# Two heads of attention side by side on TensorE's rows, in float32r parts

## The diff under test

Queries and keys are split into two float32r parts (high and low) instead of three bf16 parts. A head then takes 48 rows of stacked products (50 in the turned scores, with two rows for the maximum), and the two heads of a pair stand at partitions 0 and 64 of the same tile, so that their matmuls use different rows of the array. A score unit is now half a block row of both heads in one of two double banks, and one reduction of VectorE takes the maxima of both heads. The turned scores of both heads are issued together, first the half without the diagonal block, then the half with it. Casts and subtractions of the split are halved in number. The other users of the score ring take one of the two double banks each and use half of it.

```diff
-        self.qst, self.kst = sb("qst", [99, 2 * NS, 2, S], BF16), sb("kst", [99, 2 * NS, 2, S], BF16)
+        self.qst, self.kst = sb("qst", [128, NS, 2, S], F32R), sb("kst", [128, NS, 2, S], F32R)
...
-        self.pt = sb("pt", [128, 2, 3, 2, 512], BF16)
+        self.pt = sb("pt", [128, 2, 2, 2, 512], F32R)
...
-        self.mp = sb("mp", [16, 2, 3, 128], BF16)
+        self.mp = sb("mp", [16, 2, 2, 128], F32R)
...
                 yield from (("project", 0, i), ("project", 0, i + 1))
-                for c in range(2):
-                    yield from (("cast", 0, i, c), ("cast", 0, i + 1, c), ("rest", 0, i, c), ("rest", 0, i + 1, c))
+                yield from (("cast", 0, i), ("cast", 0, i + 1), ("rest", 0, i), ("rest", 0, i + 1))
...
                 self.s_unit[item] = z
                 z += 1
             if item[0] == "step" and item[1]:
-                z += 4
+                z += 2
                 self.s_unit["scores", *item[1]] = z - 1
             if item[0] in ("weight", "turn", "latent", "values", "oturn", "r_turn"):
                 self.unit[item] = len(self.unit)
             if item[0] == "step" and item[2]:
                 p, kb = item[2]
-                for hh in (1, 0):
-                    for qh in range(2):
+                for qh in self.halves(kb):
+                    for hh in (1, 0):
                         self.unit["T", p, kb, hh, qh] = len(self.unit)
 
     def projection(self, b, i):
...
+    def halves(self, kb):
+
+        return (1 - kb // 4, kb // 4)
...
-                qd, kd = self.qst[:, 2 * s:2 * s + 2], self.kst[:, 2 * s:2 * s + 2]
-                for c, (r0, r1) in enumerate(((0, 3), (3, 5), (5, 6))):
-                    for r in range(r0, r1):
-                        e.dma_start(qd[16 * r:16 * r + 16], src[0, h:h + 2, c].rearrange("h d v t -> d h v t")).then_inc(done, 16)
-                for r0, n in ((0, 3), (48, 2), (80, 1)):
-                    e.dma_start(kd[r0:r0 + 16 * n], src[1, h:h + 2, 0:n].rearrange("h c d v t -> (c d) h v t")).then_inc(done, 16)
+                qd, kd = self.qst[:, s].bitcast(F32), self.kst[:, s].bitcast(F32)
+                for hh in range(2):
+                    r = 64 * hh
+                    for dst, of, c0, c1 in ((qd[r:r + 32], 0, 0, 2), (qd[r + 32:r + 48], 0, 0, 1),
+                                            (kd[r:r + 16], 1, 0, 1), (kd[r + 16:r + 48], 1, 0, 2)):
+                        e.dma_start(dst, src[of, h + hh, c0:c1].rearrange("c d v t -> (c d) v t")).then_inc(done, 16)
             if kind == "msend":
...
-        def scores(n, o, u, z):
-            s = n % (2 * NS)
-            w.wait_ge(*self.stacked[n // 2 % NS].at(144 * (n // 2 // NS + 1)))
-            w.wait_ge(*self.s_read.at(z - 3))
+        ring = [ps[:, 1024 * i:1024 * i + 1024] for i in range(2)]
+
+        def scores(p, o, u, z):
+            s = p % NS
+            w.wait_ge(*self.stacked[s].at(128 * (p // NS + 1)))
+            w.wait_ge(*self.s_read.at(z - 1))
+            done = [None, None]
             for col, t, key, ln, side in self.score_pieces(o):
                 if col // 512 == u:
-                    ins = e.matmul(bank[z % 4][:, col - 512 * u:col - 512 * u + ln], self.qst[0:96, s, side, 128 * t:128 * t + 128],
-                                   self.kst[0:96, s, 1 - side, key:key + ln], start=True, stop=True)
-            ins.then_inc(self.s_filled.sem, 1)
-
-        def turned(p, kb, hh, qh):
-            s, a = (2 * p + hh) % (2 * NS), self.unit["T", p, kb, hh, qh]
-            w.wait_ge(*self.m_rows[p % NS].at(64 * (p // NS + 1)))
-            w.wait_ge(*self.taken.at(a - 2))
+                    for hh in range(2):
+                        r, c = 64 * hh, 512 * hh + col - 512 * u
+                        done[hh] = e.matmul(ring[z % 2][:, c:c + ln], self.qst[r:r + 48, s, side, 128 * t:128 * t + 128],
+                                            self.kst[r:r + 48, s, 1 - side, key:key + ln], start=True, stop=True)
+            for hh in range(2):
+                done[hh].then_inc(self.s_filled.sem, 1)
+
+        def turned(p, kb, qh):
+            s, a = p % NS, self.unit["T", p, kb, 1, qh]
+            w.wait_ge(*self.m_rows[s].at(64 * (p // NS + 1)))
+            w.wait_ge(*self.taken.at(a - 1))
+            done = [None, None]
             for q0, ln, side in self.turned_pieces(kb, qh):
-                ins = e.matmul(turns[a % 3][:, q0 - 512 * qh:q0 - 512 * qh + ln], self.kst[0:99, s, side, 128 * kb:128 * kb + 128],
-                               self.qst[0:99, s, 1 - side, q0:q0 + ln], start=True, stop=True)
-            if qh == kb // 4:
-                w.wait_ge(*self.shifted.at(2 * p + 2 - hh))
-                ins = e.transpose(turns[a % 3][:, 128 * (kb % 4):128 * (kb % 4) + 128], self.Sd[:, (2 * p + hh) % 4, kb, :], self.ident[:])
-            ins.then_inc(self.filled.sem, 1)
+                for hh in (1, 0):
+                    r, c = 64 * hh, q0 - 512 * qh
+                    done[hh] = e.matmul(turns[(a + 1 - hh) % 3][:, c:c + ln], self.kst[r:r + 50, s, side, 128 * kb:128 * kb + 128],
+                                        self.qst[r:r + 50, s, 1 - side, q0:q0 + ln], start=True, stop=True)
+            for hh in (1, 0):
+                if qh == kb // 4:
+                    w.wait_ge(*self.shifted.at(2 * p + 2 - hh))
+                    done[hh] = e.transpose(turns[(a + 1 - hh) % 3][:, 128 * (kb % 4):128 * (kb % 4) + 128], self.Sd[:, (2 * p + hh) % 4, kb, :], self.ident[:])
+                done[hh].then_inc(self.filled.sem, 1)
         z = 0
         for item in self.plan:
...
-                of = bank[z % 4]
+                w.wait_ge(*self.s_read.at(z - 1))
+                of = ring[z % 2][:, 0:512]
...
             if kind == "step":
                 score, turn = at
-                for hh in range(2):
-                    for u in range(2):
-                        if score:
-                            scores(2 * score[0] + hh, score[1], u, z)
-                            z += 1
-                        if turn:
-                            turned(*turn, 1 - hh, u)
+                for u in range(2):
+                    if score:
+                        scores(*score, u, z)
+                        z += 1
+                    if turn:
+                        turned(*turn, self.halves(turn[1])[u])
             if kind == "W":
...
-                b, i, c = at
+                b, i = at
                 j = 8 * b + i
-                w.wait_ge(*(self.part_lo.at(self.part_at(b, i, 0) + 1) if c else self.s_taken("project", b, i)))
-                w.wait_ge(*self.parts_out[j % 2].at(96 * (j // 2)))
-                e.activation(self.pt[:, j % 2, c], self.qs[:, i % 2], ACT.Copy).then_inc(self.part_hi.sem, 1)
+                w.wait_ge(*self.s_taken("project", b, i))
+                w.wait_ge(*self.parts_out[j % 2].at(64 * (j // 2)))
+                e.activation(self.pt[:, j % 2, 0], self.qs[:, i % 2], ACT.Copy).then_inc(self.part_hi.sem, 1)
...
-                    i = self.p_slot(p, kb, hh)
-                    w.wait_ge(*self.weighed.at(i // 2 - 1))
-                    for qh in range(2):
-                        a = self.unit["T", p, kb, hh, qh]
-                        w.wait_ge(*self.filled.at(a + 1))
+                w.wait_ge(*self.weighed.at(8 * p + kb - 1))
+                for qh in self.halves(kb):
+                    for hh in (1, 0):
+                        i, a = self.p_slot(p, kb, hh), self.unit["T", p, kb, hh, qh]
+                        w.wait_ge(*self.filled.at(a + 1 if qh == kb // 4 else self.unit["T", p, kb, 0, qh] + 1))
                         e.activation(self.P[:, i % NP, 512 * qh:512 * qh + 512], turns[a % 3], ACT.Exp).then_inc(self.taken.sem, 1)
...
             if kind == "step" and at[0]:
                 p, o = at[0]
-                for hh in range(2):
-                    for u in range(2):
-                        of = bank[z % 4].rearrange("p (b k) -> p b k", k=128)
-                        z += 1
-                        w.wait_ge(*self.s_filled.at(z))
-                        if o == self.DIAG:
+                for u in range(2):
+                    of = ring[z % 2].rearrange("p (h b k) -> p h b k", h=2, k=128)
+                    z += 1
+                    w.wait_ge(*self.s_filled.at(2 * z))
+                    if o == self.DIAG:
+                        for hh in range(2):
                             if p >= 2:
                                 w.wait_ge(*self.full("T", p - 2, 7, hh, 1))
                             for t in range(4):
-                                ins = e.tensor_tensor_reduce(self.Sd[:, (2 * p + hh) % 4, 4 * u + t, :], of[:, t], self.Dm[:], 1.0, LOWEST, ALU.mult, ALU.max,
+                                ins = e.tensor_tensor_reduce(self.Sd[:, (2 * p + hh) % 4, 4 * u + t, :], of[:, hh, t], self.Dm[:], 1.0, LOWEST, ALU.mult, ALU.max,
```

(46 more changed lines are left out.)

81 lines of the change are left out of this document (39 added, 42 removed).

## The computation

```
x = x + 0.5 * ffn(layernorm(x))
x = x + attn(layernorm(x))
x = x + 0.5 * ffn(layernorm(x))

def attn(x):                                   # b, s, d = 16, 1024, 256; H = 16, HD = 16
    q = x @ W_q;  k = x @ W_k;  v = x @ W_v
    latent_kv = (k + v) @ W_down_kv            # 64 wide
    k_rec = heads(latent_kv @ W_up_k);  v_rec = heads(latent_kv @ W_up_v)
    scores = heads(q) @ k_rec.T / sqrt(d)
    scores = scores * exp(-0.01 * abs(t[:, None] - t[None, :]))
    return merge(softmax(scores) @ v_rec) @ W_o

def ffn(x):                                    # 8 experts, the 2 best of each token
    w, i = top_k(x @ router_w + router_b, 2);  w = softmax(w)
    return sum over the two of  w * ((silu(x @ we_gate[i]) * (x @ we_up[i])) @ we_down[i])
```

## Where the time went without the edit

| what | before |
|---|---|
| median of 3 runs (lowest, highest) | 5886.17 us (5877.46, 5887.37) |
| profiled execution: its time, its span | 5877.99 us, 5876.1 us |
| TensorE matmul busy | 5395.3 us (92%) |
| TensorE weight load busy | 3229.0 us (55%) |
| VectorE, ScalarE, GpSimd busy | 4597.7 us (78%), 3304.0 us (56%), 2827.1 us (48%) |
| TensorE busy from 1800 to 4800 us of the span, in its stretches | 970.65 of 1000 us (1800 to 2800), 977.60 of 1000 us (2800 to 3800) |
| granted clock of TensorE in these two stretches | 0.99, 0.99 |

### One profiled run, no edit

One profiled execution on the slowest core, in us unless ns is written; L12 is line 12 of the kernel. 1 busy time (PEld: TensorE's weight loads), 2 busy tenths in 40 slices (PEclk: granted clock), 3 DMA queues, 4 the chain that ended last, 5 costly groups with the idle time before them and its releaser, 6 DMA issues.

```text
span 5876.1 us, 114753 instructions
## 1 busy us (share of the span) xinstructions
PE 5395.3 (92%) x35920; PEld 3229.0 (55%) x35920; DVE 4597.7 (78%) x14385; ACT 3304.0 (56%) x6581; POOL 2827.1 (48%) x2873
## 2 busy tenths in 40 slices
PE   5559999389999999999999999999999999699997
PEld 5558888134444444444444444444444444588886
DVE  7735555577888888888888888888888997555776
ACT  1124444146666666666766666666676666344443
POOL 6740000253647657566475564765756423300455
PEclk9999999689999999999999999999999999799998
DMA  5533333543545555555455454555554543433777
GB/s 174 170 110 105 105 104 102 137 100 82 131 103 126 115 113 128 107 119 127 98 126 116 109 131 104 127 115 110 128 107 113 113 78 67 148 105 118 234 244 232
DMA packets 538507, 731.84 MB, mean 125 GB/s; under 512 B 80280, under 2 KB 454208, under 8 KB 537920
## 3 DMA queue, kind: packets, MB, share of 16 engines
q1 hardware_dynamic: 488768, 590.22, 41.5%
q0 software_dynamic: 49152, 134.28, 7.7%
HBM read 426.70 MB, written 297.53 MB: 123 GB/s over the span
## 4 chain that ended last, share of the span: by engine, by line
PE 70%; POOL 14%; DVE 6%; issue 4%; DMA 3%; SPq 1%; ACT 1%; POOLq 0%; DVEq 0%; ACTq 0%
PE psum L396 13%; PE psum L1315 13%; PE psum L1166 13%; PE psum L1175 10%; PE psum L413 7%; POOL xs L658 4%; PE psum L1179 3%; DVE at_mx L1456 2%; PE psum L385 2%; PE psum L404 2%; POOL at_xT L1616 2%; PE psum L1223 2%; POOL at_Sd L1694 2%; DMA at_xT<-ys,at_yib 2%; POOL at_XR L1625 1%
## 5 line engine op out<-in xcount | busy, mean ns | idle before, releaser
L1379 ACT ACTIVATE at_P<-psum 128x512 f32<-128x512 f32 x4096 | 2124.5, 604 | 972.6 <-PE psum L1175 552.5
L1456 DVE TENSOR_REDUCE at_mx<-psum 128x4 f32<-128x512 f32 x3584 | 2220.2, 682 | 258.1 <-PE psum L1166 252.5
L1166 PE MATMUL psum<-at_kst,at_qst 96*128 96x128 bf16 (+3 forms) x7168 | 1598.6, 293 | 53.6 <-DVE at_mx L1456 31.3
L1175 PE MATMUL psum<-at_qst,at_kst 99*128 99x512 bf16 (+3 forms) x5120 | 1462.5, 319 | 55.5 <-ACT at_P L1379 55.5
L1166 PEld LDWEIGHTS psum<-at_kst,at_qst 96*128 96x128 bf16 x7168 | 617.6, 99 | 1315.6 <-DVE at_mx L1456 509.3
L1315 PE MATMUL psum<-at_P,at_V 128*17 128x512 f32 x8192 | 1090.7, 604 | 0.0
L1694 POOL TENSOR_TENSOR at_Sd<-at_Sd,at_m 128x1024 f32<-128x1024 f32 x256 | 484.0, 1897 | 817.1 <-DVE at_m L1465 816.3
L1175 PEld LDWEIGHTS psum<-at_qst,at_kst 99*128 99x128 bf16 x5120 | 490.9, 98 | 200.2 <-ACT at_P L1379 87.6
L1179 PE MATMUL psum<-at_ident,at_Sd 128*128 128x128 f32 x2048 | 566.1, 276 | 0.0
L1451 DVE CUSTOM_DVE_ANT_0 at_Sd<-psum,at_Dm 128x128 f32<-128x128 f32 x2048 | 442.8, 286 | 93.0 <-PE psum L1166 92.9
L699 POOL DMA_INDIRECT m2Y<-ys,m2yi x256 | 245.6, 960 | 513.4 <-ACT m2X L456 438.1
(11 more groups left out here) (267 smaller groups left out, 8122.5 us busy)
## 6 DMA issues: line engine op xcount, KB each, us to landing
parts<-at_pt SPq DMA_DIRECT2D x768, 128.0 KB
at_qst<-parts SPq DMA_DIRECT2D x768, 128.0 KB
at_kst<-parts SPq DMA_DIRECT2D x128, 384.0 KB
m2X<-xs SPq DMA_DIRECT2D x288, 128.0 KB
ys<-m2X SPq DMA_DIRECT2D x288, 128.0 KB, 1.7
m1X<-xs SPq DMA_DIRECT2D x264, 128.0 KB
ys<-m1X SPq DMA_DIRECT2D x264, 128.0 KB, 1.7
at_kst<-parts SPq DMA_DIRECT2D x128, 256.0 KB
```

The source lines that it names most:

```text
L1166: ins = e.matmul(bank[z % 4][:, col - 512 * u:col - 512 * u + ln], self.qst[0:96, s, side, 128 * t:128 * t + 128], self.kst[0:96, s, 1 - s ...
L1175: ins = e.matmul(turns[a % 3][:, q0 - 512 * qh:q0 - 512 * qh + ln], self.kst[0:99, s, side, 128 * kb:128 * kb + 128], self.qst[0:99, s, 1 ...
L1379: e.activation(self.P[:, i % NP, 512 * qh:512 * qh + 512], turns[a % 3], ACT.Exp).then_inc(self.taken.sem, 1)
L1456: e.tensor_reduce(self.mx[:, p % 2, hh, 8 * o + 4 * u:8 * o + 4 * u + 4], of, op=ALU.max, axis=AX.X).then_inc(self.s_read.sem, 1)
```

## On the chip

Run time went up by 10.3%.

The kernel after takes 6501.15 us (median of 10 runs, 6448.86 to 6549.78) against 5885.53 us before (median of 10): 616 us slower, a ratio of 1.1032 (95% interval 1.0996 to 1.1069). The profiled execution after took 6548.94 us, 0.7% above the median.

A forecast was written before the change was run, and what follows sets the result against it. TensorE was taken to bound attention. A 0.35 us gain against a 0.35 to 0.5 us wait and 0.05 us for the ring netted about +0.05 us on each of 1024 steps: 5935 us, range 5600 to 6220.

The forecast's parts named there:

- a gain of 0.35 us a step on TensorE: Attention matmuls: two heads side by side on the array save about 0.35 us a step, 0.90 us if fully overlapped.
- a new wait of 0.35 to 0.5 us: Each attention step: the second turned pair waits for the first pair's first exponential to free banks, costing 0.35 to 0.5 us.
- 0.05 us for the smaller score ring: Attention: two score slots instead of four add perhaps 0.05 us a step where routing or projection comes between.
- estimated 0.2 us of matmul tail: Part of the second turned pair's wait: 0.2 us of matmul tail on top of the 0.60 us exponential.
- fear of serial loads: Attention weight loads: twelve float32r loads a step, 0.18 us each, take 2.1 us if serial, against 1.8 us of matmul replaced.

## Review

### Why the prediction was wrong

The forecast was 5935 us, from a gain of 0.35 us a step on TensorE against a new wait of 0.35 to 0.5 us and 0.05 us for the smaller score ring. These terms add up to a loss of 0.05 to 0.20 us a step, and the forecast took the low end. It was right that the kernel gets slower; the loss is 616 us, and the range ended at 6220.

**The main cause is the score ring of two double banks, shared with projections, norm, output and routing: 291 of the 616 us in the change's own order of work. This is the term that failed first: the forecast gave it 0.05 us a step, about 50 us, and it cost 0.28.** With four single banks put back and all else of the change left, the kernel took 6210 us instead of 6501. The forecast counted only how long TensorE waits for a slot. That wait is indeed small: the ring's users other than the score units waited 52 us for VectorE's maxima in 678 steps, 0.08 us a step, of which 0.045 us is new, and TensorE's idle time was 0.55 us a step with the double banks against 0.52 us with the single ones. What the ring takes in this order is the clock. Between 1800 and 4800 us the granted clock was 0.89 with two double banks and 0.98 with four single ones, and TensorE was busy 3.87 and 3.48 us for the same step. In this stretch 121 of 677 value products took more than 1.3 us, against 17 of 748 with the single banks and 9 of 810 before.

Where the clock falls is seen in the traces; what makes it fall is argued. With the double banks it fell 42 times in that stretch (a value product over 1.3 us behind one that took less). 22 times the router's logits or a projection had just waited 0.55 to 0.64 us for the ring, waits that the kernel with single banks does not have, and each came close behind a wait for an exponential. Nine times the router's logits came without a ring wait. The other 11 times the router's ranking had waited 1.9 to 2.0 us, but that wait is not new with the double banks: with single banks it takes 1.4 to 1.5 us ahead of all 10 falls, and in the kernel before 1.8 to 2.4 us ahead of all 8.

The ring's price also hangs on the order of TensorE's work. With the value product between the two turned pairs and a score unit at either end of the step, the same exchange took the kernel from 6494 to 6203 us, again 291. With the value product there and both score units at the start of the step, it took it only from 6236 to 6213, 23 us, which is within the noise. So that order had already given back 265 us with the double banks in place, and the two remedies do not add.

**The gain on TensorE was mis-sized too, and the wait is larger than it.** With the four single banks back the loss is still 325 us, with nearly the full clock. In the changed kernel a plain step, one without diagonal scores or other stages' work, took 3.29 us at the full clock (median of 256), against 2.96 us before:

```profile
1985.63 1.05 PE L1322 MATMUL psum<-at_P,at_V 128*17 128x512 f32 x8
1986.61 0.50 PE L1169 MATMUL psum<-at_kst,at_qst 48*128 48x512 f32 x2
1986.95 0.39 PE L1182 MATMUL psum<-at_qst,at_kst 50*128 50x512 f32 x2
1987.19 0.40 PE L1169 MATMUL psum<-at_kst,at_qst 48*128 48x256 f32 x4
1988.13 0.49 PE L1182 MATMUL psum<-at_qst,at_kst 50*128 50x128 f32 x4 [0.55 <-ACT at_P L1385]
1988.55 0.44 PE L1187 MATMUL psum<-at_ident,at_Sd 128*128 128x128 f32 x2
1988.92 1.05 PE L1322 MATMUL psum<-at_P,at_V 128*17 128x512 f32 x8
```

This is one such step of the changed kernel, from value product (L1322) to value product, with score pairs (L1169), turned pairs (L1182) and the transposes (L1187). In the median step 0.54 us of the 3.29 is the wait of the second turned pair for the first exponential; the 2.75 us left are 0.21 us less than before. So the forecast's sum comes to 0.54 - 0.21 = 0.33 us a plain step, where it had 0.05. Over all steps of the stretch the wait is 313.7 us in 678 steps, 0.46 us, inside the 0.35 to 0.5 us of the forecast (its estimated 0.2 us of matmul tail is 0.15 us in these rows: a turned matmul lasts 0.39 us, with 0.24 us to the next start); the gain of 0.35 us is not reached in the plain steps of any kernel here. Where the value product fills the wait, a plain step without a wait takes 2.85 us, 0.1 less than before.

The mechanism of the gain is there all the same. The two matmuls of a pair run side by side, and a pair behind another pair takes 0.24 us to the next start (1986.95 to 1987.19), little more than the 0.22 us of a single bf16 unit of 512 columns before. Behind the value product, which uses all rows, it takes 0.34 us (1986.61 to 1986.95). The loads overlap as well: one lasts 207 ns on average instead of 99, but 7168 of them keep the load path busy for 663.7 us, 0.09 us each, as in bf16. So the forecast's fear of serial loads, 2.1 us a step, did not come true in the pairs.

**Issued one head at a time, the row tiles gain nothing.** With float32r parts on two row tiles as the only change, in the old order and with the old rings, the kernel took 6059 us, 176 us more than before, with TensorE busy 99% of the attention stage. There a score unit of one head runs beside a turned unit of the other, and the pairs stand next to the value product and to single transposes, which use all rows: a pair takes 0.34 us, a transpose 0.25 instead of 0.11, and a load of the scores 0.15 us of busy time. A plain step at the full clock takes 2.89 to 3.13 us, 3.00 on average, instead of 2.96; the step with the diagonal scores, 16 matmuls of 128 columns with a load each, takes 3.52 us instead of 2.98 (before, from 3021.89 to 3024.87 us):

```profile
2907.74 0.98 PE psum L1314 x8
...
2911.26 1.02 PE psum L1203 x8
```

These are, with the float32r parts alone, the starts of a diagonal step and of the work behind it. By these steps about 0.1 us a step is lost at the full clock, some 110 of the 176 us by estimate ((7 x 0.04 + 0.54)/8 us in each of 1024 steps). The rest goes with the clock, 0.95 instead of 0.99. Six of its 18 falls from 1800 to 4800 us have no wait over 0.2 us ahead of them, five of these at the router's matmuls of 8 columns: there the value product behind them takes 1.84 us, and in the kernel before the same matmuls (0.79 us) are followed by a value product of 0.98 us. Eight falls stand behind waits of 0.5 to 3.4 us, most of them for the stacks of keys.

The Trainium skill ("TensorE: Matmul & The Clock Gate", section "Weight-path perf modes — Fast Weight Load (FWL) and DoubleRow") says that the fast weight load is not used for FP32 weights. The loads in float32r, 207 against 99 ns in bf16, go the same way; no run shows the mode itself. The same page of the Trainium skill (section "Measured speedup vs the span model") gives a group of tiles about the time of one matmul plus a few ns for each tile. The common start and the 0.24 us of a pair behind a pair come close to it; the 0.34 us of a pair behind a matmul on all rows does not, and the measurement decides.

**The wait was sized about right, but taking it away gives back less than its length.** Issued as before, one head at a time, without that wait, the kernel took 151 us less (6059 instead of 6210, both with four single banks), not the 470 us that 0.46 us in each of 1024 steps make: the waiting kernel ran at a clock of 0.98 and has the cheaper pairs, the one without the wait at 0.95. Putting the value product into the gap, with the score units apart and four single banks, took the wait itself away (16 us left of 354) and left the time at 6203 us, since waits for VectorE and for the stacks of keys took its place and the clock fell to 0.95.

Taken back one after the other, the parts of the change are worth 291 us for the ring, 151 us for the pairs and their wait, and 176 us for the float32r parts on row tiles. That these add up to the loss proves nothing, since each is the difference of two kernels in a row; in another order of taking back, the order of TensorE's work is worth 265 us and the ring 23.

What stays open is why the clock falls more often with the row tiles, and why it is higher in a kernel that waits in every step (0.98) than in two that don't (0.95); and why the ring costs next to nothing in one of three orders. The runs show where it falls and what it costs, not the rule behind it. Which of loads and streaming sets the 0.34 us of a pair behind a matmul on all rows was not separated either.

### What to carry to other kernels

A shallower ring can cost through TensorE's clock far more than its waits add up to: look at the granted clock of the stage and compare one and the same instruction at both levels (here 0.98 and 1.84 us), not only at idle time. Measure such a price in more than one order of work: here it was 291 us in two orders and 23 us in a third. Before a row-tiled form replaces a packed one, price the pair by its neighbours: here a pair of float32r units took 0.24 us behind another pair and 0.34 us behind a matmul on all rows, against 0.45 us for two bf16 units in turn. And filling a gap is only a gain if the next round trip is not right behind it.

### What was not expected of the hardware

- Less idle time went with a lower clock. With a wait of about half a microsecond in every step (0.52 us idle) the granted clock was 0.98; with that gap filled (0.23 us idle) it was 0.95, and the kernel took as long (6210 and 6203 us). Over whole executions the clocks do not meet either: 0.953 to 0.965 in the four of the first, 0.928 to 0.939 in the four of the second. Where the idle time lies differs: in the second kernel 17 of the 26 falls stood behind a wait of 0.7 to 5.3 us for the stacks of keys.
- The clock also fell without a wait: six of 18 times at 99% busy with 48 and 50 rows for each matmul. The mean was 0.95, against 0.99 for the same order of work with 96 and 99 rows in bf16.
- Units of two heads overlap by themselves when they stand next to each other in program order on different rows, without being written as a pair: starts 2905.76 and 2905.77 us.
